# Rounding to FP4: the magic number is made on ScalarE as a bf16 absolute value, and clamped on VectorE inside the two instructions that add and subtract it

### What is the reference?

```python
_GRID = jnp.array([0.0, 0.5, 1.0, 1.5, 2.0, 3.0, 4.0, 6.0])
_MID = jnp.array([0.25, 0.75, 1.25, 1.75, 2.5, 3.5, 5.0])

def fp4_quant_dequant(x):            # in blocks of 16 along the last dim
    scale = jnp.maximum(jnp.max(jnp.abs(xb), axis=-1, keepdims=True) / 6.0, 1e-12)
    xn = xb / scale
    idx = jnp.searchsorted(_MID, jnp.abs(xn))
    q = _GRID[idx] * jnp.sign(xn) * scale
```

### Which lines change?

The rounding's magic number is made in another way. ScalarE takes the absolute value of the divided value times 2^22 and writes it as bf16 (`x_magic`, `h_magic`). The `lift` on VectorE becomes one `scalar_tensor_tensor` that takes the maximum of it with `LEAST` and subtracts the value; the second one (`drop`) takes the same maximum and subtracts the first result. The two instructions of `grid_steps` are gone from VectorE. Each `lift` now waits for ScalarE's result, and ScalarE's instruction waits for VectorE's `divide`. POOL in the last turn has no such instruction, so it clamps the magic number by one of its own. In the tail of the last turn VectorE does both pairs' starts first and then both lifts. The rounding of the weights is left as it is.

```diff
+LIFT = 2.0 ** 22
+LEAST = LIFT + 2.0 ** 15
+X_STEPS, H_STEPS = 5, 5
...
-                magic = sb(name + "_magic", [P, 2 * HID])
+                magic = sb(name + "_magic", [P, 2 * HID], BF16)
...
             def scale_hidden(f, group, pair):
...
                 pool.wait_ge(f.h_lifted.sem, f.h_lifted.at(group, pair + 1))
-                pool.tensor_tensor(q.rounded, q.rounded, q.magic, ALU.subtract).then_inc(
+                pool.tensor_scalar(q.magic, q.magic, LEAST, 1.0, ALU.max, ALU.mult).then_inc(
+                    magic_clamped, 1)
+                clamped[0] += 1
+                pool.wait_ge(magic_clamped, clamped[0])
+                pool.tensor_tensor(q.rounded, q.magic, q.rounded, ALU.subtract).then_inc(
                     f.h_rounded.sem, 1)
...
+            def x_magic(f, group):
+
+                act.wait_ge(f.steps.sem, f.steps.at(group, 4))
+                act.wait_ge(f.h_rounded.sem, f.h_rounded.at(group, 0))
+                act.activation(f.quant_x.magic, f.xq[:], ACT.Abs, scale=LIFT).then_inc(
+                    f.x_magic.sem, 1)
+
+            def h_magic(f, group, pair):
+
+                act.wait_ge(f.steps.sem, f.steps.at(group, X_STEPS + H_STEPS * pair + 5))
+                act.wait_ge(f.x_rounded.sem, f.x_rounded.at(group, 1))
+                act.wait_ge(f.h_rounded.sem, f.h_rounded.at(group, pair))
+                act.activation(f.quant_h.magic, f.h[pair][:].rearrange("p t n -> p (t n)"),
+                               ACT.Abs, scale=LIFT).then_inc(f.h_magic.sem, 1)
...
+                if turn.has_ffn_b and k == 15:
+                    h_magic(ffn_b, old, 1)
...
                         decay_in(turn.old, k + 1)
+                    if turn.has_mid and k == 4:
+                        x_magic(ffn_a, turn.mid)
+                    if turn.has_mid and k in (8, 12):
+                        h_magic(ffn_a, turn.mid, k // 4 - 2)
+                    if turn.is_last and k in (2, 6):
+                        h_magic(ffn_b_aside, late, k // 4)
...
+                    if turn.has_old and k == 5:
+                        x_magic(ffn_b, turn.old)
+                    if turn.has_ffn_b and k == 10:
+                        h_magic(ffn_b, turn.old, 0)
+                    if turn.has_new:
                         cross(turn.new, k)
                     mixer_rest(turn, k)
...
-            def grid_steps(f, group, q, values, n):
-
-                step = f.steps
-                dve.wait_ge(step.sem, step.at(group, n + 4))
-
-                dve.tensor_scalar(q.magic.bitcast(U32), values.bitcast(U32), EXPONENT, None,
-                                  ALU.bitwise_and).then_inc(step.sem, 1)
-                dve.wait_ge(step.sem, step.at(group, n + 5))
-                dve.tensor_scalar(q.magic, q.magic, 1.0, ROUND, ALU.max, ALU.mult
-                                  ).then_inc(step.sem, 1)
-
-            def lift(f, group, q, values, n):
-
-                dve.wait_ge(f.steps.sem, f.steps.at(group, n + 6))
-                return dve.tensor_tensor(q.rounded, values, q.magic, ALU.add)
+            def lift(q, values):
+
+                return dve.scalar_tensor_tensor(q.rounded, q.magic, LEAST, values, ALU.max,
+                                                ALU.subtract)
+
+            def drop(q):
+
+                return dve.scalar_tensor_tensor(q.rounded, q.magic, LEAST, q.rounded, ALU.max,
+                                                ALU.subtract)
...
                     for pair, f in enumerate((ffn_b, ffn_b_last)):
                         hidden_start(f, turn.old, pair)
-                        hidden_end(f, turn.old, pair)
+                    for pair, f in enumerate((ffn_b, ffn_b_last)):
+                        hidden_lifted(f, turn.old, pair)
```

More of the change, by code:

```diff
@@ L593, in vector_rest @@
                 if turn.has_mid and k == 7:
-                    pool.wait_ge(ffn_a.steps.sem, ffn_a.steps.at(mid, 12))
+                    pool.wait_ge(ffn_a.steps.sem, ffn_a.steps.at(mid, X_STEPS + 5))
                 if turn.has_mid and k in (8, 12):
@@ L923, in body @@
                         ffn_tanh(f, turn.old, pair)
+                    for pair, f in enumerate((ffn_b, ffn_b_last)):
+                        h_magic(f, turn.old, pair)
                     for pair, f in enumerate((ffn_b, ffn_b_last)):
@@ L1018, in ffn_input_lifted @@
                 q = f.quant_x
-                grid_steps(f, group, q, f.xq[:], 0)
-                lift(f, group, q, f.xq[:], 0).then_inc(f.steps.sem, 1)
+                dve.wait_ge(f.x_magic.sem, f.x_magic.at(group, 1))
+                lift(q, f.xq[:]).then_inc(f.steps.sem, 1)
             def ffn_input_end(f, group):
                 q = f.quant_x
-                dve.wait_ge(f.steps.sem, f.steps.at(group, 7))
-                dve.tensor_tensor(q.rounded, q.rounded, q.magic, ALU.subtract).then_inc(
-                    f.x_rounded.sem, 1)
+                dve.wait_ge(f.steps.sem, f.steps.at(group, X_STEPS))
+                drop(q).then_inc(f.x_rounded.sem, 1)
                 dve.wait_ge(f.x_rounded.sem, f.x_rounded.at(group, 1))
@@ L1039, in hidden_up @@
             def hidden_up(f, group, pair):
-                dve.wait_ge(f.steps.sem, f.steps.at(group, 7 + 7 * pair + 1))
+                dve.wait_ge(f.steps.sem, f.steps.at(group, X_STEPS + H_STEPS * pair + 1))
                 dve.wait_ge(f.gu_ps.sem, f.gu_ps.at(group, pair + 1))
@@ L1068, in hidden_start @@
                 hidden_divided(f, group, pair)
[L1070 to L1071 removed]
             def hidden_lifted(f, group, pair):
[L1074 to L1079 removed]
+                dve.wait_ge(f.h_magic.sem, f.h_magic.at(group, pair + 1))
+                lift(f.quant_h, hidden(f, pair)).then_inc(f.h_lifted.sem, 1)
             def hidden_scaled(f, group, pair):
@@ L1083, in hidden_scaled @@
                 dve.wait_ge(f.h_lifted.sem, f.h_lifted.at(group, pair + 1))
-                dve.tensor_tensor(q.rounded, q.rounded, q.magic, ALU.subtract).then_inc(
-                    f.h_rounded.sem, 1)
+                drop(q).then_inc(f.h_rounded.sem, 1)
                 dve.wait_ge(f.h_rounded.sem, f.h_rounded.at(group, pair + 1))
@@ L1459, in gates @@
                 if f is ffn_b:
-                    pe.wait_ge(f.steps.sem, f.steps.at(group, 7 + 1 if pair else 0))
+                    pe.wait_ge(f.steps.sem, f.steps.at(group, X_STEPS + 1 if pair else 0))
                 for t in range(2):
```

27 lines of the change are left out of this document (11 added, 16 removed).

### What does the profiler show before the change?

How to read it: one execution, slowest core, us unless ns; L and a number is a source line. 1 busy time by engine, 2 the same in 40 slices (tenths; PEclk the granted TensorE clock), 3 DMA queues, 4 the chain that set the end, 5 groups by cost and what they waited for, 6 DMA issues and landing times. The chain is left out here.

```text
span 1402.6 us, 17119 instructions
## 1 busy us (share of the span) xinstructions
PE 1130.2 (81%) x5421; PEld 623.9 (44%) x5421; DVE 1066.6 (76%) x1672; ACT 907.3 (65%) x1781; POOL 411.7 (29%) x349
## 2 busy tenths in 40 slices
PE   3875988898878987798888988798888987775865
PEld 1433444444544454444544455444544454433533
DVE  1755568877997799887997789877897788855654
ACT  3542679567785769566785769567785768447631
POOL 3010006520354006520354006520354005422641
PEclk8986899899999999999999999999999999886895
DMA  2000001100020102101120002100010002101100
GB/s 72 1 8 0 19 13 61 38 1 32 31 67 9 32 1 68 38 1 32 31 61 16 31 1 68 38 0 32 31 53 16 32 1 60 38 6 41 60 23 8
DMA packets 31401, 41.11 MB, mean 29 GB/s; under 512 B 4617, under 2 KB 14674, under 8 KB 31314
## 3 DMA queue, kind: packets, MB, share of 16 engines
q1 hardware_dynamic: 31314, 40.02, 9.2%
HBM read 37.65 MB, written 2.36 MB: 29 GB/s over the span
## 5 line engine op out<-in xcount | busy, mean ns | idle before, releaser
L611 POOL TENSOR_TENSOR read<-state,c_row 128x1024 f32<-128x1024 f32 x128 | 300.1, 2356 | 303.9 <-DVE state L1120 108.7
L1120 DVE TENSOR_TENSOR_SCAN state<-decay,bank 128x512 f32<-128x512 f32 x256 | 296.1, 1203 | 61.5 <-PE bank L1438 52.3
L1454 PE MATMUL bank<-read,ident 128*128 128x512 f32 x512 | 262.9, 643 | 1.1 <-POOL read L611 1.1
L1438 PE MATMUL bank<-ident,drive_by_token 128*128 128x128 f32 x1024 | 166.2, 299 | 111.3 <-DVE state L1120 96.3
L705 ACT ACTIVATE drive_by_token<-dtu_t,b_t 128x256 f32<-128x256 f32 x512 | 217.0, 497 | 7.2 <-PE bank L1438 7.1
L693 ACT ACTIVATE decay<-dt,neg_a 128x510 f32<-128x510 f32 x256 | 169.5, 712 | 65.8 <-DVE state L1120 65.7
L1438 PEld LDWEIGHTS bank<-ident,drive_by_token 128*128 128x128 f32 x1024 | 122.6, 151 | 177.3 <-issue 114.8
L1379 PE MATMUL bank<-znt,omega 128*128 128x512 f32 x256 | 144.8, 649 | 18.3 <-ACT sqf L684 18.3
L1130 DVE TENSOR_TENSOR s_sb<-bank,causal 128x512 f32<-128x512 f32 x128 | 87.9, 687 | 76.6 <-PE bank L1392 76.5
L681 ACT ACTIVATE expf<-bank,minus_s,root2s 128x512 f32<-128x512 f32 x128 | 99.5, 777 | 64.6 <-PE bank L1379 63.6
L1454 PEld LDWEIGHTS bank<-read,ident 128*128 128x128 f32 x512 | 99.3, 211 | 87.2 <-issue 81.5
(11 more groups left out here) (237 smaller groups left out, 1723.4 us busy)
## 6 DMA issues: line engine op xcount, KB each, us to landing
c_row<-c_rows SPq DMA_DIRECT2D x128, 256.0 KB, 3.1
xa<-x_dram SPq DMA_DIRECT2D x8, 256.0 KB, 3.7
out_dram<-x SPq DMA_DIRECT2D x8, 256.0 KB, 2.3
omega<-omega_t_dram SPq DMA_DIRECT2D x1, 512.0 KB
c_rows<-xdbl SPq DMA_DIRECT2D x8, 32.0 KB, 1.6
wqkv<-w_qkv_t_dram SPq DMA_DIRECT2D x1, 192.0 KB
state<-w_down_dram SPq DMA_DIRECT2D x1, 176.0 KB, 2.3
state<-w_gate_dram SPq DMA_DIRECT2D x1, 128.0 KB, 2.1
```

What stands on the lines that cost most here:

```text
L611: pool.tensor_tensor(read[:, s % STATE_BUFFERS], state[:, s % STATE_BUFFERS], c_row[:, s % C_BUFFERS].unsqueeze(1).broadcast_to([P, DT, TO ...
L1120: dve.tensor_tensor_scan(state[:, s % STATE_BUFFERS, c], decay[:, s % 2, c].rearrange("p b t -> p (b t)"), bank[:, DRIVE_BANK + c], 0.0, A ...
L1438: last = pe.transpose(bank[:, DRIVE_BANK + c, t * P:(t + 1) * P], by_token[:, s % DRIVES, t, c * P:(c + 1) * P], ident[:])
L1454: last = pe.matmul(bank[:, 6 + k], ident[:], read[:, s % STATE_BUFFERS, k], start=(s == 0), stop=(s == STATES - 1))
```

### What were the times without the change?

| | us |
|---|---|
| three runs | 1402.59, 1404.43 (median), 1406.11 |
| the profiled execution (its span) | 1402.6 |
| PE busy | 1130.2 (81%) |
| DVE busy | 1066.6 (76%) |
| ACT busy | 907.3 (65%) |
| POOL busy | 411.7 (29%) |
| one full turn | 158 |

### What was expected?

No engine alone bounds (PE busy 136, DVE 133, ACT 111 of 158 us a turn); six full turns -12.9, turn 1 -1, turn 8 -1.1, turn 9 +0.75 sum to -14.3: 1390 at the median, range 1381 to 1402.

### Faster or slower?

The kernel now needs 1.6% less time.

The changed kernel takes 1383.6 us (median of four runs, 1378.8 to 1386.5) against 1405.3 for the kernel before on the same chip: a ratio of 0.984, 95% interval 0.981 to 0.987. The forecast was 1390.

A forecast was written before the change was run, and what follows sets the result against it.

The forecast's parts named there:

- the first half pays in full: Rival, chance 0.14: ACT doesn't hold slot 8's lift, or PE loses fewer half-clock stretches; 0.4 to 1.2 us more a turn.
- The new instructions, tables, ACT's order: Lift at 0.89 us, ScalarE's magic 0.78 and 0.62, no new table loads, ACT's busy stretch delaying slot 8's lift.
- Sites A to C: ffn_a's x (slot 4), pair 0 (slot 8), pair 1 (slot 12): gains of 1.64 for A and B, 1.1 for C.
- A and B together give 1.25: Slots 4 and 8: 1.25 us in three full turns where ACT holds the lift, 2.03 in the other three, mean 1.64.
- POOL's 0.29: Slot 8: the new lift runs 0.29 us longer beside POOL's read, so the saving is 1.12, not 1.41.
- Site D: ffn_b's x: DVE saves 0.91 us, but PE waits only 0.15; gain 0.15, bounds 0 and 0.9.
- Sites E and F: ffn_b's pair 0 (slot 10) gains 0.78 us; pair 1 (slot 15) loses 1.5, its lift waiting for ACT's magic.
- The clock: PE's half-clock stretches: fewer of them was part of a rival (0.14), 0.4 to 1.2 us more a turn.
- its own sign of being wrong: The forecast is wrong if PE's clock pattern changes by more than one stretch of half clock a turn.
- Turn 8: First half gains 3.1 us; in the second ACT's magic delays xskip and costs 2.0; net -1.1.
- Turn 9: Slot 2 gains about 0.9 us, x 0.25, the tail loses 1.9 with POOL's clamp taken at 0.95; net +0.75.
- POOL's two chains back to back: Sign in the tail: POOL's two chains of clamps, subtractions and products, 4.1 us each, follow one another directly.

The follow-up runs named there:

- e1: The changed kernel with the new rounding in ffn_a only; ffn_b's x, its hidden pairs and the whole last turn rounded as before: 1372.0 us, 0.9776.
- e4: The changed kernel with ScalarE's magic of ffn_b's pair 1 moved from slot 15 to slot 14, between drive and decay: 1378.0 us, 0.9801.
- e8: The changed kernel with only ffn_b's pair 1 (slot 15) rounded as before, everything else new: 1375.8 us, 0.9795.
- e5: The changed kernel with x_magic of turn 8 placed behind xskip and xdbl: 1376.5 us, 0.9793.
- e3: The changed kernel with the hidden part of the last two groups (in the last turn) rounded as before, old tail order: 1374.7 us, 0.9796.
- e6: The changed kernel with the clamp of the last turn moved from GpSimd to VectorE, ahead of each lift: 1370.1 us, 0.9760.
- e7: The changed kernel with three edits: pair 1's magic early, turn 8's x_magic behind xdbl, the clamp on VectorE: 1366.4 us, 0.9734.
- b1: e7 plus one line: in the tail ScalarE's second magic no longer waits until GpSimd has rounded pair 0: 1366.7 us, 0.9725.
- e2: The changed kernel with the new rounding in ffn_b only; ffn_a and the hidden part of the last turn as before: 1404.4 us, 1.0005.
- s1: The changed kernel with the new rounding only at ffn_a's pair 1 (slot 12), all other places as before: 1388.1 us, 0.9892.
- s2: The changed kernel with the new rounding only at ffn_a's x (slot 4), all other places as before: 1394.2 us, 0.9925.
- s3: e1 plus one useless VectorE tensor_tensor of 128x704 in slot 12 of six turns: 1384.0 us, 0.9859.

### Why was the prediction right, and where it wasn't?

The direction and the range were right, and most steps of the sum. That 1390 lies as near as 6 us is partly luck: the six full turns gave 16.1 more than forecast, and the rest 10.4 less, of which 4.1 is the start and mostly scatter. The measured time also lies where a rival put it (1381 to 1385, "the first half pays in full"), but not by that rival's mechanism as a whole: ACT does hold the lift of slot 8, and of the 2.7 that a full turn gave beyond the forecast, on average, 0.8 are in the first half (3.6 less from the first scan to mask 0, forecast 2.74) and 1.8 in the second (1.2 less, forecast 0.6 more).

- *The new instructions, tables, ACT's order.* Right: 0.89, 0.78 and 0.62 as taken, 48 table loads as before, the lift of slot 8 released by ACT.
- *Sites A to C.* Together 2.8 a turn, forecast 2.74. "A and B together give 1.25" in some turns and 2.03 in others became 1.7 in all. The lift of slot 8 did not inherit POOL's 0.29: it waits for ACT until POOL's `read` is over (553.93; the lift starts at 554.32). The lift of slot 12 did, with 1.17.
- *Site D.* "PE waits only 0.15; what hides the rest is PE's own work": wrong, 0.9 instead of 0.15. The row was read in a turn in which PE then went to half clock. In `e1`, without that stretch and without D, PE waits 1.41 for ACT's `sqf` at the next products, and in the changed kernel 0.72:

```profile
630.40 1.10 PE L1450 MATMUL bank<-znt,omega 128*128 128x512 f32 x2 [1.41 <-ACT sqf L711]
```

```profile
632.25 1.10 PE L1405 MATMUL bank<-znt,omega 128*128 128x512 f32 x2 [0.72 <-ACT sqf L696]
```

  ACT came late because its `cross` waited for DVE's mask, and the mask stood behind the rounding; `cross` in `e1` and in the changed kernel:

```profile
626.29 0.38 ACT L741 ACTIVATE s_sb<-bank 128x256 f32<-128x256 f32 x1 [1.63 <-DVE s_sb L1198]
```

```profile
628.13 0.39 ACT L726 ACTIVATE s_sb<-bank 128x256 f32<-128x256 f32 x1 [0.71 <-DVE s_sb L1157]
```

  The path was DVE, ACT, PE; I had looked at DVE to PE alone.
- *Sites E and F.* -0.7 for -0.78, and +1.5 for +1.5; `e4` and `e8` confirm F's cause.
- *The clock.* Not in the sum, only in a rival (0.14, "0.4 to 1.2 us a turn"). The 1.9 a turn that no instruction of the change accounts for lie where PE's half-clock stretches went or came, and are more than the rival allowed; that the clock gave them is argued from their place. They and D make up the 16 us of the six turns' excess. The prediction named its own sign of being wrong, a clock pattern that changes by more than one stretch a turn. By that sign it was wrong in half of the turns: half-clock time fell from 16.6 to 10.2 us in those like the one at 680.69, almost two stretches of 3.4 us, and from 13.7 to 10.2 in the others.
- *Turn 8.* "x_magic waits for divide ahead of xskip": right, and the 2.0 too, as the rows of `e5` show. From scan 15 to the next first scan it became +4.2 all the same; `e1` has 2.1 of them without any magic in turn 8, and their cause stays open. In turn 8 as a whole a first half 3.9 shorter (3.1 forecast) hides it.
- *Turn 9.* "The clamp: L642, 322 ns for 128 elements, by size no more than the 1.67 of a two-input one; I take 0.95": this step failed. It takes 2.58, a bound from a two-input instruction was no bound at all, and the turn lost 5.6 for 0.75. With `e3` and with `e6` the loss is gone. The sign "POOL's two chains back to back" didn't come either: POOL is idle 0.83 between them.

So the change as a whole owes its gain to `ffn_a`. The sites in `ffn_b` and the last turn together took back some 10 us of the 32 that `e1` shows, some 6 of them in the last turn (`e3`).

### What carries over to other kernels?

Before the last microseconds of a repeated stage are added up, look at TensorE's granted clock in it: here one useless 0.88 us instruction in six turns cost 12 us, and one microsecond a turn saved at site F was taken back in two of six turns, in the one shown beside another stretch at half clock. Test parts of a change alone, since the best part can beat the whole. And price an operation on GpSimd by a run with its own type and operation, not by a neighbour with more inputs.

### What did the runs show of the hardware?

- GpSimd's `tensor_scalar` (max, then mult) on 128x704 bf16 took 2559 to 2600 ns, VectorE's (max) on the same tile 317 to 334 (`e6`; 725 once, beside GpSimd). GpSimd's two-input subtraction of the same size took 1.53 us. The Trainium skill, "GPSIMD Engine Reference", section 4.1 "Engine selection", has an elementwise operation with one input on GpSimd at about the line rate and only those with two inputs twice as slow as VectorE; the measurement disagrees for this instruction, which has one input and takes longer than the one with two. No run here separates the type from the second operation.
- VectorE's clamp in bf16 (0.32) is faster than its f32 counterpart of the earlier trace rows (0.53 for L1004). The Trainium skill, "VectorE: DVE Perf Modes", section "What auto-detection actually checks", says that an instruction whose tensors are all 16-bit with a step of one, with a single source and its destination in SBUF and even or equal outer dimensions, takes the fastest mode; the shorter time agrees, and the trace doesn't show the mode itself. `scalar_tensor_tensor` with one bf16 input gained nothing: 892 ns, as the tensor_tensor in f32.
- Where the pattern of PE's granted clock repeats, turns repeat to a few hundredths of a microsecond. Kernels with different instructions in a turn settled at the same two lengths, 153.6 (the changed kernel, `e1`, `e3`, `e5`, `e6`, `e7`, `b1`) and 157.0 (`e2`, `s1`, `s2`, `s3`); `e4` and `e8`, with turns of 151.8 to 155.5, didn't settle, and neither did the kernel before. The settled length doesn't follow the half-clock time in it, which is 7 us in `e1`, 10 in the changed kernel and 14 in `e7`, all at 153.6. That the clock is what ties the turns is argued from this and from PE's busy time, which moves between 131.9 and 136.5 us for the same matmuls; no run here could hold the clock fixed, so it stays open.
